# Moving one chunk's norm statistics on VectorE, and adding three unread fp32 products on TensorE in the last slots

**Profiler page.** One profiled execution on the slowest core, in us unless ns is written; L12 is line 12 of the kernel. 1 busy time (PEld: TensorE's weight loads), 2 busy tenths in 40 slices (PEclk: granted clock), 3 DMA queues, 4 the chain that ended last, 5 costly groups with the idle time before them and its releaser, 6 DMA issues.

```text
span 797.1 us, 10361 instructions
## 1 busy us (share of the span) xinstructions
PE 749.5 (94%) x3256; PEld 532.2 (67%) x3256; DVE 561.0 (70%) x1291; ACT 421.3 (53%) x759; POOL 242.4 (30%) x196
## 2 busy tenths in 40 slices
PE   3879999999999999999999999999999699999975
PEld 1335778787888888888888888888776334444433
DVE  5988776557798567637647665773246889999983
ACT  8793763564765345345426435441123367777651
POOL 0001121032354343343343333331112234444441
PEclk9999999999999999999999999999999989999997
DMA  7464220002323113202301310202052446666301
GB/s 201 160 232 151 61 72 1 1 14 79 106 75 112 39 41 80 92 14 83 103 14 46 110 57 14 80 13 74 1 132 66 100 126 159 162 170 172 94 27 41
DMA packets 31286, 67.27 MB, mean 84 GB/s; under 512 B 4800, under 2 KB 5184, under 8 KB 31232
## 3 DMA queue, kind: packets, MB, share of 16 engines
q1 hardware_dynamic: 31232, 66.60, 28.3%
HBM read 45.61 MB, written 4.19 MB: 62 GB/s over the span
## 4 chain that ended last, share of the span: by engine, by line
PE 67%; issue 13%; POOL 8%; DVE 8%; ACT 3%; DMA 1%; SPq 0%; POOLq 0%; DVEq 0%; ACTq 0%
PE ps L674 20%; PE ps L676 19%; PE ps L675 19%; POOL pn L1127 4%; PE ps L645 3%; POOL en L1076 2%; POOL pw L857 1%; DMA lb<-in_lora_attn_b 1%; PE ps L464 1%; PE ps L463 1%; PE ps L700 1%; PE ps L905 1%; DVE stats L535 1%; DVE piece_d L394 1%; DVE piece_c L390 1%
## 5 line engine op out<-in xcount | busy, mean ns | idle before, releaser
L674 PE MATMUL ps<-x_hi,w_hi 128*128 128x512 f32 x448 | 176.3, 393 | 0.2 <-POOL w_lo L525 0.2
L676 PE MATMUL ps<-x_hi,w_lo 128*128 128x512 f32 x448 | 174.7, 390 | 0.0
L675 PE MATMUL ps<-x_lo,w_hi 128*128 128x512 f32 x448 | 174.3, 389 | 0.0
L790 POOL TENSOR_TENSOR h_lo<-hf,h_hi 128x512 fp32r<-128x512 f32 x56 | 74.0, 1321 | 247.1 <-ACT h_hi L785 247.1
L799 DVE TENSOR_TENSOR acc<-acc,ps 128x512 f32<-128x512 f32 x112 | 76.4, 685 | 74.1 <-PE ps L676 74.1
L674 PEld LDWEIGHTS ps<-x_hi,w_hi 128*128 128x128 f32 x448 | 84.1, 188 | 21.7 <-issue 4.1
L778 DVE TENSOR_TENSOR hf<-hf,ps 128x512 f32<-128x512 f32 x56 | 38.4, 686 | 84.1 <-PE ps L676 84.1
L525 POOL TENSOR_TENSOR w_lo<-wt,w_hi 128x512 fp32r<-128x512 f32 x42 | 62.4, 1486 | 113.8 <-ACT w_hi L518 113.8
L676 PEld LDWEIGHTS ps<-x_hi,w_lo 128*128 128x128 f32 x448 | 84.1, 188 | 17.9
L675 PEld LDWEIGHTS ps<-x_lo,w_hi 128*128 128x128 f32 x448 | 84.2, 188 | 17.2
L772 ACT ACTIVATE hf<-ps 128x512 f32<-128x512 f32 x56 | 33.5, 598 | 107.5 <-PE ps L676 107.5
(11 more groups left out here) (153 smaller groups left out, 1320.2 us busy)
## 6 DMA issues: line engine op xcount, KB each, us to landing
codes_sb<-in_codes SPq DMA_DIRECT2D x40, 256.0 KB, 3.0
scale_sb<-in_scale_rows SPq DMA_DIRECT2D x80, 128.0 KB, 2.9
kc<-ku SPq DMA_DIRECT2D x64, 128.0 KB, 3.5
kx<-ku SPq DMA_DIRECT2D x32, 256.0 KB, 3.8
lft<-in_lora_ft SPq DMA_DIRECT2D x14, 512.0 KB, 4.4
acc<-in_x SPq DMA_DIRECT2D x4, 1024.0 KB, 8.7
ctx<-in_ctx SPq DMA_DIRECT2D x16, 256.0 KB, 5.3
out<-fin SPq DMA_DIRECT2D x16, 256.0 KB, 4.5
```

Source lines behind the costliest of these rows:

```text
L674: nc.tensor.matmul(bank, hi, rhs_hi, start=start, stop=False)
L675: nc.tensor.matmul(bank, hi, rhs_lo, start=False, stop=False)
L676: return nc.tensor.matmul(bank, lo, rhs_hi, start=False, stop=stop)
L790: nc.gpsimd.tensor_tensor(h_lo[:, c % 2, i], hf[:, i], h_hi[:, c % 2, i].bitcast(F32), ALU.subtract).then_inc(hlo_done, 1)
```

**Starting point.**

| what | value |
|---|---|
| measured times, median (range) | 798.52 us (797.0 to 798.75) |
| the profiled execution: own time, span | 799.29 us, 797.1 us |
| busy share of the span: TensorE, VectorE, ScalarE, GpSimd | 94%, 70%, 53%, 30% |
| stretch 630 to 640 us: TensorE busy, VectorE busy, granted clock | 4.68 us, 8.71 us, 0.78 |
| stretch 680 to 740 us: TensorE busy, VectorE busy, granted clock | 60.00 us, 59.13 us, 1.00 |
| stretch 780 to 785 us: TensorE busy, granted clock | 3.10 us, 1.00 |
| stretch 790 to 797 us: TensorE busy, granted clock | 2.55 us, 0.50 |
| `x_mean` of the fourth chunk on VectorE | 0.36 us and 0.17 us |
| `x_rstd` of the third chunk on VectorE, first start to last end | 0.74 us |

**Task.**

```python
x = x + _L0_attn_ref(_layernorm(x), ...)       # 4-bit weights with LoRA: q+k+v, o, gated FFN
x = x + _L0_xattn_ref(_layernorm(x), ctx, ctx) # autocorrelation: spectra, top 8 lags, softmax, gather
x = x + _L0_ffn_ref(_layernorm(x), ...)        # top-1 router over 8 rank-16 experts

def _layernorm(x, axis=-1, eps=1e-05):
    m = jnp.mean(x, axis=axis, keepdims=True)
    v = jnp.var(x, axis=axis, keepdims=True)
    return (x - m) / jnp.sqrt(v + eps)
```

**Change tried.** On VectorE the first two of the fourth chunk's four statistics move in between the last additions of the first sublayer, and `x_rstd` of the third chunk moves one addition up. The other two statistics move from slots 2 and 3 to slots 4 and 5, and `x_mean`, `x_pow` and `x_rstd` of the fourth chunk from slot 3 to slot 5. TensorE gets three products whose result nobody reads, of the `KW` bank of PSUM, each of 128 x 128 by 128 x 512 in fp32: two in slot 19 and one in slot 20.

```diff
+    def pe_keep_warm(pe):
+
+        nc.tensor.matmul(ps[:, KW], spec[:, INV], eb[:], start=True, stop=True)
...
                     pool_divide(pool, *a[:2])
-                if (a := at(3)) and a[0] == 0:
+                if (a := at(5)) and a[0] == 0:
                     x_pow(pool, NCH + 3)
...
             dve_add(dve, NG - 1, NCH - 1, 0)
+            x_rstd(dve, NCH + 2)
+            x_stat(dve, NCH + 3, 0)
             dve_add(dve, NG - 1, NCH - 1, 1)
-            x_rstd(dve, NCH + 2)
+            x_stat(dve, NCH + 3, 1)
             dve_add(dve, NG - 1, NCH - 1, 2)
...
                     dve_shift(dve, *a[:2])
-                if (a := at(0)) and a[0] < SUB:
+                if (a := at(2)) and 2 <= a[0] < SUB:
                     x_stat(dve, NCH + 3, a[0])
-                if (a := at(3)) and a[0] == 0:
+                if (a := at(5)) and a[0] == 0:
                     x_mean(dve, NCH + 3)
...
                     dve_negate(dve, *a[:2])
-                if (a := at(3)) and a[0] == 0:
+                if (a := at(5)) and a[0] == 0:
                     x_rstd(dve, NCH + 3)
             slots(dve, piece, 6)
...
                     pe_q(pe, *a[:2])
+                if (a := at(5)) and a[0] >= TT - 2:
+                    pe_keep_warm(pe)
                 if a := at(5):
                     pe_turn_wh(pe, *a[:2])
...
                 if a := at(4):
                     pe_turn_h(pe, *a[:2])
+                if (a := at(4)) and a[0] == TT - 1:
+                    pe_keep_warm(pe)
```

**Predicted.** The prediction took VectorE to limit the kernel from slot 4 on. From 798.5 us it took off 5.8 us net at the start of the tile pipeline and 2.2 us in the tail: 790.5 us, between 788.0 and 794.5.

**After the run.** Change in run time: -0.85%.

The changed kernel took 791.91 us (median of four runs, 791.06 to 794.38) against 798.63 us of the kernel before on the same chip: a ratio of 0.9915, 95% interval 0.9894 to 0.9936, which is 5.1 to 8.5 us less. The profiled execution took 791.86 us, its span is 789.7 us (before 797.1 us), and the mean granted clock rose from 0.984 to 0.995.

A forecast was written before the change was run, and what follows sets the result against it.

The forecast's parts named there:

- the tail: In the last two slots: unread products probably hold TensorE's clock, giving back about 2.5 us, net 2.2 us.
- the opening: Where the tile pipeline starts: 7 us gained up to the first gather, 5.8 us net after slot 5's added work.
- The product for tile 3 starts earlier: Start of the tile pipeline: that TensorE product can start some 6 us earlier, 7 us gained up to the first gather.
- Less 1 to 1.5 us for what is put back into slot 5: VectorE's slot 5: statistics work moved there costs 1 to 1.5 us of the 7 us gained, leaving 5.8 us net.
- TensorE was to stay at its upper clock: Start of the tile pipeline: without the 4.71 us idle gap TensorE should keep its upper clock.
- VectorE limits all that follows, so the gain reaches the end: From slot 4 on: VectorE, busy in 59.13 of 60 us, sets the pace, so the 5.8 us net reach the end.
- The first unread product was to hold the clock to the end: Slot 19: it fits into the 1.54 us gap ahead of the drop, clock probably holds (7 in 10), about 2.5 us back.
- the second was to overrun its wait by 0.3 us: Last slots: the second unread product, 1.1 us long, exceeds its 0.68 us wait by some 0.3 us.

**Why the prediction was right, and where it was not.**

The forecast was 790.5 us in a range of 788.0 to 794.5; 791.91 us was measured. The gain has two causes, and the traces show each by itself. VectorE's chain of statistics, mean and root was taken from ahead of the first product that TensorE waited for: about 4.0 us. Unread products kept TensorE at its upper clock in the tail: 2.5 us. Between the landmarks that is 6.4 us, where the forecast had 8.0; the opening was put too high by 1.8 us and the tail too low by 0.3.

**The product for tile 3 starts earlier (predicted some 6 us, 7 us up to the first gather).** Measured 6.24 us and 7.01 us. Before, VectorE's list had the fourth chunk's four statistics, mean, a round trip to GpSimd for the power and the root ahead of the first product that TensorE waited for, and tile 12 was the first to need them. With only two statistics moved and the rest put back, the product came 1.12 us earlier instead of 6.24: the rest of the chain is the main part. That part also held a loss of its own: two operations of its root took 1.22 and 1.19 us instead of 0.16, because they started inside GpSimd's products.

**Less 1 to 1.5 us for what is put back into slot 5, 5.8 us net.** This step failed. 3.0 us were given back (2.44 us in slot 5, 0.58 us in slot 6), and 4.0 us are left. The work put in was priced by durations from other places: a variance operation of 0.17 us took 0.95 us here, since it started behind a GpSimd product and ended with it. With the VectorE and GpSimd part of the change alone, in a trace with the context tile in time and the clock up throughout, slot 5 was still 1.64 us longer than before (11.38 us; 10.24 us with mean and variance at the slot's end): that part is VectorE's.

The rest was not in the sum at all. TensorE was to stay at its upper clock; but VectorE's fuller slot kept TensorE waiting for some 1.2 us (in the changed kernel's trace a wait of 1.70 us for a late context tile covers this), and in three of the four traces with this VectorE order the clock fell there, to 0.83 from 640 to 650 us. Two kernels with the same code up to the tail and the same wait at this place show the price, in one trace each: slot 5 took 11.38 us where the clock stayed up and 11.92 us where it fell, 0.54 us more. The late context tile adds the last 0.26 us, up to the 12.18 us of the changed kernel; with the tile loaded a slot earlier slot 5 took 11.90 us. The 0.58 us in slot 6 came in all three traces with the fall (10.06, 10.07 and 10.06 us against 9.48 before); no experiment tested them by themselves.

**VectorE limits all that follows, so the gain reaches the end.** That it reaches the end is shown: from tile 2's gather to tile 13's end 116.57 us against 116.49. That VectorE is the limit is only supported: in a kernel with the old opening one VectorE operation was held up by 1.11 us, and its slot took 1.10 us longer; but TensorE counts as busy for all 60.00 us of a stretch in which VectorE is busy for 59.13.

**The tail (predicted 2.2 us).** Measured 2.50 us; alone in the kernel before, the unread products brought the same 2.49 us there, and without them the last expert product took 2.07 us. The sum was near, its parts were not, and that they made up for each other is luck. The two products that the forecast named, route (2.18 to 1.17 us) and the last expert product (2.08 to 1.12 us), gave back 1.97 us of the 2.5 us it counted; the rest came from the transposes ahead of route (1.01 to 0.60 us) and the last turn (0.48 to 0.33 us), which it did not name. The first unread product was to hold the clock to the end: with it alone route took 1.19 us, but the last expert product 2.07 us, and the tail won 1.55 us. The two later products, one of which the forecast did not price, brought the other 0.95 us. And the second was to overrun its wait by 0.3 us: it ran while ScalarE copied, and route started 1.30 us behind the transposes against 1.27 us without it.

With work that nobody reads in its waits, TensorE had a granted clock of 1.00 up to 785 us and took 1.12 us for the last expert product behind that, where the same work ran before in stretches of 0.58 and 0.50. By the Trainium skill (TensorE: Matmul & The Clock Gate, "What's actually happening") "the default state is throttled, and activity releases the throttle". The trace agrees.

What stays open: the VectorE part alone took 793.19 us, a ratio of 0.9915 like the whole change, where its trace from the first landmark accounts for 4.3 us. By the medians it brought 6.6 us and the unread products alone 2.5 us, together more than the 6.7 us of the whole change. The traces of different kernels are shifted against each other by up to 1.8 us ahead of any difference, and one small VectorE operation that waits for a GpSimd product in one execution and not in another adds 1.1 us. The timed runs alone do not separate the two parts as the traces do.

**What to carry to other kernels.**

In engines that run their lists in order, work whose reader is far off belongs behind the first operation that another engine waits for; the price of moving it is not its duration elsewhere but what it meets in its new place. Before shifting small VectorE operations, look at what GpSimd runs at that moment: moving one stalled operation out of the way shortened its slot by 1.7 us and lengthened the next by 4.7 us, because the neighbours then met GpSimd's products. In a tail of dependent small products, look for TensorE's waits: here three unread products fitted into them and held the clock, and one ahead of the first fall alone did not.

**What the runs showed of the hardware.**

- Small VectorE operations, 0.16 or 0.17 us otherwise, waited for a GpSimd product that had started before them and ended with it: 0.95 us (variance), 1.27 us, and 1.15, 1.19 and 0.97 us in a row behind three GpSimd operations. Products that read PSUM are not touched: `pc` beside GpSimd's product took 1.21 us as ever. The Trainium skill (SBUF — State Buffer, "Who interferes with whom") has it that a VectorE instruction with two SBUF inputs contends with a GpSimd instruction that reads SBUF, and that issue order decides who blocks. The trace agrees: the operations that waited have both inputs in SBUF, all but the variance, which has one and is no case of this sentence. As to the order, in the eight traces from 600 us on a small operation of the last step of the norm (`nm`) recorded 0.01 to 0.05 us ahead of the GpSimd product never waited (85 pairs), a small operation recorded 0.06 us or more behind the start of one always did (22), and three that were 0.01 us behind fell out both ways: 1.27 us twice, 0.16 us once.
- The clock's fall is not fixed by one gap: with the same code up to this place, it stayed at 1.00 behind a TensorE gap of 1.23 us in one kernel, and was 0.83 from 640 to 650 us behind a gap of 1.23 us in another. The product behind the gap took 1.13 us in the one and 1.86 us in the other.
